# Softmax attention whose results stay transposed, with their shares sent through memory

## What was changed

Results and recalled rows stay transposed: 128 rows for four heads, of which the even heads of a chunk go in one group and the odd heads in the next, so that groups write rows that the other leaves alone. TensorE's transposes after each step, ScalarE's second copy, and the transposes before the projection fall away. The sums of a step's results go by DMA to a 128x16 tile, are inverted and scaled there, stored to memory, and loaded again spread over 16 rows each. The recalled rows are made as 8 matmuls of 512 columns and 2 sets of sums, with the same way through memory for their shares (two loads of 1 MB) in step 0. The keys of groups 2 and 3 are loaded by two of six row sets per step. VectorE copies the maxima's rows one block earlier. Twelve of the sixteen projections go among the work of steps 14 and 15; the last four come behind the last sums, whose shares are made by a matmul with a matrix of ones. The layer norm's first eight tiles are normed behind the last addition.

```diff
-            def rows_of_sums(st):
-                e.wait_ge(s["raw"], st + 2)
-                for q in range(4):
-                    ins = nc.tensor.transpose(bank[4][:, q * P:(q + 1) * P], raw[:, q * P:(q + 1) * P], ident[:])
-                ins.then_inc(s["rt"], 1)
...
-                    elif kt == 2:
-                        if not first:
-                            rows_of_sums(st - 1)
-                        maxima(1)
-                    elif kt == 3:
-                        maxima(1)
-                        e.wait_ge(s["rawT"], st + 1)
-                        weighted_values(g, 0)
-                        weighted_values(g, 1)
-                    else:
-                        weighted_values(g, kt - 2)
-                        maxima(1)
+                        if st == STEPS - 1 and pair == 0:
+                            project(4 + kt // 2, (kt % 2,))
+                    if kt >= 2:
+                        weighted_values(g, kt - 2, st)
+                    elif not first:
+                        weighted_values((st - 1) // BLOCKS, TILES - 2 + kt, st - 1)
+                    maxima(1)
+                    if st == STEPS - 2 and kt >= TILES - 4:
+                        project(kt - (TILES - 4))
...
+            def gather_sums(st):
+                odd = st // BLOCKS % 2
+                e.wait_ge(s["raw"], st + 1)
+                for h in range(HPG):
+                    row = VW * h + (0 if odd else HD)
+                    e.dma_start(cden[VW * h:VW * (h + 1), :], raw[row:row + 1, :]).then_inc(s["cd"], 16)
+            def spread_shares(st):
+                odd = st // BLOCKS % 2
+                e.wait_ge(s["rdo"], st + 2)
+                e.dma_start(share_dram.rearrange("h (q n) -> h q n", n=16), cden).then_inc(s["rdst"], 16)
+                e.wait_ge(s["rdst"], 16 * 8 + 16 * (st + 1))
+                for h in range(HPG):
+                    lo = VW * h + (HD if odd else 0)
+                    e.dma_start(share[odd][lo:lo + HD, :], share_dram[h:h + 1, :].to_broadcast([HD, BLOCK])).then_inc(s["rdl"], 16)
...
             for st in range(STEPS - 1):
                 store_max((st + 1) % 3, st + 1)
+                gather_sums(st)
                 if st + 3 < STEPS:
                     e.wait_ge(s["pv"], (st + 1) * 16)
                     load_queries(st + 3)
-                    if st % BLOCKS == BLOCKS - 1 and st // BLOCKS + 2 < HGROUPS:
-                        load_keys(st // BLOCKS + 2)
+                    g, third = (st + 1) // BLOCKS + 1, (st + 1) % BLOCKS
+                    if st + 1 >= BLOCKS and g < HGROUPS and third < 3:
+                        for i in range(2):
+                            e.wait_ge(s["pv"], (st + 1) * 16 + 2 + 3 * i)
+                            load_keys(g, range(2 * third + i, 2 * third + i + 1))
+                spread_shares(st)
...
             def turn(m, r):
-                maxima(m, range(EARLY if r else 0, 64), r % 3)
+                shares_at = SHARES_AT if r >= 2 else 16
+                maxima(m, range(EARLY - 1, shares_at), r % 3)
                 if r >= 2:
                     denominators(m - 2)
+                else:
+                    recall_denominators()
+                maxima(m, range(shares_at, 64), r % 3)
                 largest(m, r % 3)
-                maxima(m + 1, range(EARLY), (r + 1) % 3)
+                maxima(m + 1, range(EARLY - 1), (r + 1) % 3)
                 rows(m, r % 3)
...
             def combine(st):
                 g, q = st // BLOCKS, st % BLOCKS
+                e.wait_ge(s["rden"], st + 2)
+                nc.gpsimd.tensor_scalar(cden, cden, omg[:, 2 + g:3 + g], None, ALU.mult).then_inc(s["rdo"], 1)
+                e.wait_ge(s["rdl"], 32 + 64 * (st + 1))
+                link(nc.gpsimd.tensor_tensor(tmp, raw, share[g % 2], ALU.mult))
+                cv = comb[:, g // 2, q * BLOCK:(q + 1) * BLOCK]
+                nc.gpsimd.tensor_tensor(cv, cv, tmp, ALU.add).then_inc(s["used"], 1)
...
-            for st in range(STEPS):
+            for st in range(STEPS - 1):
                 combine(st)
                 if st + 2 < STEPS:
                     negated(st + 2)
...
+            def last_part(i):
+                v.wait_ge(s["sden"], i + 1)
+                d, cols = lastden[i % 2], slice(i * P, (i + 1) * P)
+                to = comb[:, CHUNKS - 1, TOKENS - BLOCK + i * P:TOKENS - BLOCK + (i + 1) * P]
+                link(nc.vector.reciprocal(d, bank[i][:, 0:P]))
+                link(nc.vector.scalar_tensor_tensor(out=d, in0=raw[:, cols], scalar=omglast, in1=d, op0=ALU.mult, op1=ALU.mult))
+                nc.vector.tensor_tensor(to, to, d, ALU.add).then_inc(s["last"], 1)
```

More of the change, by code:

```diff
@@ L70 @@
 K_PARTS = [0, 1, 0, 1, 2, 0]
-FEAT = 2
-LATE_FACTORS = (2, 8)
+SPLITS = [(w, b) for w in (1, 0) for b in range(BLOCKS)]
+PBUFS = BLOCKS + 1
+DVE_THIRDS, POOL_THIRDS = (0, 2, 4, 6), (1, 3, 5, 7)
+THIRDS_BEHIND = {2: (0,), 4: (2,), 6: (4,)}
 KEYS_AT = 18
-RECALL_AT = 54
+RECALL_AT = 58
+SHARES_AT = 44
 class Chain:
@@ L278, in layer_norm, with out_norms, out_stats @@
         return (s, base), dve, act, pe, pool
-    def out_stats(v, s_out, at, t, tag):
+    def out_norms(v, t, tag):
+        if tag in followed:
+            followed[tag][1](v, t)
+    def out_stats(v, s_out, at, t, tag, norm=True):
         if tag not in followed or t == 0:
@@ L1188, in softmax_attention @@
         feat = [r.rearrange("p (w u) n -> p w (u n)", w=2) for r in rope]
-        raw, rawT = rope[0][:, 0, :], rope[1][:, 0, :]
+        raw, tmp = rope[0][:, 0, :], rope[0][:, 1, :]
+        share = [rope[1][:, i, :] for i in range(2)]
+        cd2 = rope[1][:, 2, 0:256].rearrange("p (i n) -> p i n", i=8)
+        lastden = [rope[1][:, 3, i * P:(i + 1) * P] for i in range(2)]
         mx = [c(16 * 4).rearrange("p (i k) -> p i k", i=16) for _ in range(3)]
@@ L1211, in softmax_attention @@
         c = Carve()
+        c.at = late
+        wo = c(CHUNKS * DIM).rearrange("p (k e) -> p k e", k=CHUNKS)
+        sum_rows = c(P)
         c.at = k_room
@@ L1264, in load_queries, with load_keys @@
                 for i, part in enumerate(Q_PARTS):
[L1265 to L1271, removed]
+                    e.dma_start(QS[b][HD * i:HD * (i + 1)], own_rows(q_dram[part], g)[:, :, col:col + BLOCK]).then_inc(s_q[b], 16)
+            def load_keys(g, rows=range(6)):
+                for i in rows:
+                    e.dma_start(KS[g % 2][HD * i:HD * (i + 1)], own_rows(k_dram[K_PARTS[i]], g)).then_inc(s_k[g % 2], 16)
             def store_max(b, st):
@@ L1290, in sync @@
-            e.wait_ge(s["qd"], 16 * CHUNKS * (BLOCKS - 1))
+            for n in range(PBUFS, N):
+                store_parts(n)
+            e.wait_ge(s["qd"], 16 * CHUNKS * BLOCKS)
+            e.dma_start(KS[0][STACK:STACK_M].rearrange("r h n -> r (h n)"), a["ones_rows"]).then_inc(s["keyones"], 16)
             e.wait_ge(s["va"], TILES)
-            for ks in KS:
-                e.dma_start(ks[STACK:STACK_M].rearrange("r h n -> r (h n)"), a["ones_rows"]).then_inc(s["keyones"], 16)
             load_queries(1)
@@ L1295, in sync @@
             load_queries(2)
-            e.wait_ge(s["mem"], 1)
+            e.dma_start(KS[1][STACK:STACK_M].rearrange("r h n -> r (h n)"), a["ones_rows"]).then_inc(s["keyones"], 16)
+            load_keys(1)
             e.dma_start(wo, a["Wo_T"].rearrange("(k p) e -> p k e", p=P)).then_inc(s["wo"], 16)
-            load_keys(1)
+            e.dma_start(sum_rows, a["sum_rows"]).then_inc(s["wo"], 16)
             store_max(0, 0)
+            e.wait_ge(s["comb"], 10)
+            for i in range(2):
+                for u in range(4):
+                    e.dma_start(cd2[:, 4 * i + u, :], rows_d[32 * u:32 * u + 8, i, :]).then_inc(s["cd"], 16)
@@ new lines, in sync @@
+            e.wait_ge(s["rdo"], 1)
+            for i in range(2):
+                for u in range(4):
+                    ch, blk = u // 2, 2 * i + u % 2
+                    e.dma_start(recall_dram[8 * ch:8 * ch + 8, blk * BLOCK:(blk + 1) * BLOCK].rearrange("h (q n) -> h q n", q=16),
+                                cd2[:, 4 * i + u, :]).then_inc(s["rdst"], 16)
+            e.wait_ge(s["rdst"], 16 * 8)
+            for ch in range(CHUNKS):
+                e.dma_start(spread[:, ch, :], recall_dram[8 * ch:8 * ch + 8].rearrange("h (o n) -> h o n", o=1)
+                            .to_broadcast([8, HD, TOKENS])).then_inc(s["rdl"], 16)
@@ L1311, in pe, with projected @@
             e.wait_ge(ln["xnT"], ln_base["xnT"] + TILES // 2)
-            for n in range(SPLITS):
-                w, blk = 1 - n // BLOCKS, n % BLOCKS
+            def projected(n):
+                w, blk = SPLITS[n]
                 if n >= 2:
@@ L1321, in pe, with values @@
                 ins.then_inc(s["qk"], 1)
-                values(e, n)
-            for t in range(SPLITS, TILES):
-                values(e, t)
+            def values(t):
+                if t >= 2:
+                    e.wait_ge(s["va"], t - 1)
```

(122 more changed lines are left out.)

260 lines of the change are left out of this document (105 added, 155 removed).

## The computation

```python
q, k, v = (split_heads(q), split_heads(k), split_heads(v))      # q and k after rotary embedding
k_feat = elu(k) + 1.0
memory = einsum('bhsd,bhse->bhde', k_feat, v)
norm_term = k_feat.sum(axis=2)
q_feat = elu(q) + 1.0
mem_out = einsum('bhsd,bhde->bhse', q_feat, memory)
denom = einsum('bhsd,bhd->bhs', q_feat, norm_term)[..., None]
mem_out = mem_out / denom
scores = einsum('bhqd,bhkd->bhqk', q, k) * scale
attn = einsum('bhqk,bhkd->bhqd', softmax(scores, axis=-1), v)
g = sigmoid(gate)
combined = g * mem_out + (1.0 - g) * attn
return combined.transpose(0, 2, 1, 3).reshape(B, S, H) @ Wo.T
```

## Baseline

| | |
|---|---|
| time, median of 3 runs | 1379.08 us (1378.63 to 1380.44) |
| profiled execution: its own time, its span | 1380.57 us, 1378.8 us |
| TensorE busy over the span | 1262.7 us (92%) |
| VectorE busy over the span | 1037.0 us (75%) |
| ScalarE busy over the span | 704.1 us (51%) |
| 680 to 720 us (middle of the steps): PE, DVE, ACT busy of 40 us | 39.79, 38.73, 30.78 us |
| share of the chain that ended last: PE, DVE | 80%, 10% |
| ScalarE's L1556, mean of one (two per key tile) | 1022 ns |
| VectorE's L1629, mean of one (64 per step) | 686 ns |
| weight loads of L1371 waiting for the copy of L1643 | 9.9 us in 14 waits |
| DMA into the keys' buffer, each of 256 KB, issue to landing | 8.8 us |

### Profiler output for the unedited kernel

One profiled execution on the slowest core, in us unless ns is written; L12 is line 12 of the kernel. 1 busy time (PEld: TensorE's weight loads), 2 busy tenths in 40 slices (PEclk: granted clock), 3 DMA queues, 4 the chain that ended last, 5 costly groups with the idle time before them and its releaser, 6 DMA issues.

```text
span 1378.8 us, 32205 instructions
## 1 busy us (share of the span) xinstructions
PE 1262.7 (92%) x13816; PEld 675.0 (49%) x13816; DVE 1037.0 (75%) x2202; ACT 704.1 (51%) x929; POOL 234.6 (17%) x289
## 2 busy tenths in 40 slices
PE   6899889899989588689999999999999999999977
PEld 5454677765448354273444444444344444444254
DVE  7465641864565669699999989999899999997074
ACT  3212012242220334646777777777677777777932
POOL 2421030115000439332000000000000000000012
PEclk9999999999999799699999999999999999999998
DMA  9699054034964004630000040000400000000011
GB/s 344 212 369 379 1 200 175 18 110 150 380 260 145 1 1 134 132 55 2 14 14 2 13 60 14 14 2 14 59 14 2 14 14 14 14 2 2 2 62 62
DMA packets 48783, 119.80 MB, mean 87 GB/s; under 512 B 12444, under 2 KB 41214, under 8 KB 44286
## 3 DMA queue, kind: packets, MB, share of 16 engines
q1 hardware_dynamic: 47108, 112.55, 24.8%
q0 software_dynamic: 1536, 5.24, 1.2%
HBM read 103.92 MB, written 13.65 MB: 85 GB/s over the span
## 4 chain that ended last, share of the span: by engine, by line
PE 80%; DVE 10%; issue 3%; ACT 3%; DMA 2%; POOL 1%; SPq 1%; DVEq 0%; ACTq 0%; POOLq 0%
PE psum L1371 16%; PE psum L1434 15%; PE psum L1410 15%; PE psum L456 6%; PE psum L571 5%; PE psum L472 3%; PE psum L516 3%; DVE area L1629 3%; PE psum L1043 2%; PE psum L538 2%; PE psum L861 2%; ACT area L1556 1%; PE psum L440 1%; PE psum L271 1%; PE psum L872 1%
## 5 line engine op out<-in xcount | busy, mean ns | idle before, releaser
L1629 DVE TENSOR_REDUCE area<-psum 128x1 f32<-128x512 f32 x1024 | 646.4, 686 | 55.4 <-PE psum L1371 43.7
L1556 ACT ACTIVATE area<-psum 128x1024 f32<-128x1024 f32 x512 | 497.2, 1022 | 178.5 <-PE psum L1410 177.5
L1371 PE MATMUL psum<-area 96*32 96x512 bf16 (+1 forms) x3856 | 379.2, 383 | 21.5 <-DVE area L1629 8.5
L1410 PE MATMUL psum<-area 99*32 99x512 bf16 x4096 | 321.4, 381 | 2.7 <-ACT area L1556 2.7
L1434 PE MATMUL psum<-area 128*32 128x512 f32 x2048 | 268.1, 594 | 1.3 <-issue 1.3
L1371 PEld LDWEIGHTS psum<-area 96*32 96x32 bf16 (+1 forms) x3856 | 118.8, 96 | 181.0 <-issue 64.7
L1410 PEld LDWEIGHTS psum<-area 99*32 99x32 bf16 x4096 | 118.3, 97 | 160.2 <-issue 71.0
L1752 POOL TENSOR_TENSOR area<-area 128x16 f32<-128x16 f32 x16 | 3.5, 217 | 605.3 <-DVE area L1650 605.3
L1434 PEld LDWEIGHTS psum<-area 128*32 128x32 f32 x2048 | 68.6, 111 | 56.4 <-issue 13.1
L257 ACT COPY xnT<-psum 128x512 f32<-128x512 f32 x48 | 27.8, 587 | 131.5 <-PE psum L271 131.0
L456 PE MATMUL psum<-xnT,area 128*128 128x512 f32 (+1 forms) x192 | 86.0, 597 | 0.4 <-ACT area L592 0.4
(11 more groups left out here) (221 smaller groups left out, 1375.9 us busy)
## 6 DMA issues: line engine op xcount, KB each, us to landing
area<-in_expert_rows SPq DMA_DIRECT2D x32, 2176.0 KB, 10.0
area<-q_parts SPq DMA_DIRECT2D x96, 64.0 KB, 2.3
area<-k_parts SPq DMA_DIRECT2D x24, 256.0 KB, 8.8
dispatch_table<-xn SPq DMA_DIRECT2D x2, 2048.0 KB, 9.3
area<-in_L_ffn_switch_w SPq DMA_DIRECT2D x16, 256.0 KB, 4.2
k_parts<-area SPq DMA_DIRECT2D x8, 384.0 KB, 3.3
q_parts<-area SPq DMA_DIRECT2D x6, 384.0 KB, 13.3
x_res<-in_L_attn_x SPq DMA_DIRECT2D x4, 512.0 KB, 5.8
```

Source lines behind the costliest of these rows:

```text
L1371: ins = nc.tensor.matmul(bank[5 + (b + j) % 3][r:r + width, :], QS[b][0:STACK, h, qt * P + r:qt * P + r + width], KS[keys % 2][0:STACK, h, ...
L1410: ins = nc.tensor.matmul(bank[h][r:r + VW, :], KS[g % 2][0:STACK_M, h, kt * P + r:kt * P + r + VW], QS[b][0:STACK_M, h, :], start=True, st ...
L1556: nc.scalar.activation(PT[kt % 4][:, 2 * pair:2 * pair + 2, :], psum[:, 2 * pair * 512:(2 * pair + 2) * 512].rearrange("p (h n) -> p h n", ...
L1629: nc.vector.tensor_reduce(mx[r][:, j // 4, j % 4:j % 4 + 1], bank[5 + (r + j) % 3], AX_X, ALU.max).then_inc(s["mxd"], 1)
```

## Forecast, written ahead of the run

TensorE was taken as the bound in the sixteen steps. Gains of 16 us (steps), 5 us (keys' load), 1 us (start) and 4 us (end) sum to 26 us, giving 1353 us, with a range of 1341 to 1369 us.

## Timing with the edit

The kernel now needs 1.1% less time.

The kernel after takes 1364.57 us (median of 4 runs, 1363.0 to 1366.68), against 1379.76 us for the kernel before beside it (4 runs): a ratio of 0.989, 95% interval 0.9872 to 0.9907, or 15 us. The profiled executions differ by 13.9 us (spans of 1378.8 and 1364.9 us).

| piece, from the profiled executions | before, us | after, us | after less before |
|---|---|---|---|
| start of the run to the first reduction of maxima | 565.1 | 566.0 | +0.9 |
| from there to the second copy of rows (start, step 0) | 97.7 | 104.2 | +6.5 |
| 13 intervals between copies (steps 1 to 13) | 567.0 | 544.2 | -22.8 |
| the interval to the last copy (step 14) | 41.9 | 42.4 | +0.5 |
| last copy to ScalarE's copy of the last results (step 15) | 38.6 | 47.2 | +8.6 |

A forecast was written before the change was run, and what follows sets the result against it.

The forecast's parts named there:

- The steps give 16 us: Attention steps: dropping the transposes and copying the maxima's rows one block earlier saves 1.1 us in each of 15 steps, 16 us.
- second bound: Attention steps: VectorE's 64 reductions keep it 38.73 of 40 us busy, so it takes back some of the gain.
- Spreading the keys' load saves 5 us: Keys' loads of 1.5 MB at one go: spreading them removes the halt and slower matmuls behind, saving 5 us.
- At the start, one reduction and part of the recall's arithmetic leave VectorE's chain: 1 us gained: Start of the layer: VectorE has one reduction and part of the recall's arithmetic less to do, saving 1 us.
- Twelve projections move for 4 us: Last two steps: twelve projection tiles, 1.08 us each at the end, move in and cost about 4 us there.
- the end gains 4 us net: End: moved tiles, less their cost and some 5 us for the last four, with eight tiles normed later: 4 us net.
- the sums come late, and TensorE waits 3 us per step: Rival: late sums hold up GpSimd's negation, TensorE waits some 3 us in 14 steps, about 1395 us; slower given 0.07.

## Afterwards

### Why the prediction was right, and where its sum was off

The main cause of the measured outcome is the shorter step. TensorE is full in the attention's steps, and a step was 43.1 us where its sixteen key tiles fill 41.6 us. The change takes it to 41.86 us, 1.24 us less, which is 16 us over the 13 steps (1 to 13) that can be compared. With the four transposes of the results and their copy put back alone, the step was 42.68 us and the kernel took 1377.75 us, level with the kernel before; with the copy of the maxima's rows put back to its later place alone, the step was 42.27 us and the kernel took 1373.5 us. 0.82 and 0.41 us make up 1.23 of the 1.24 us.

- **The steps give 16 us.** Right, in size and in its two parts: 1.1 us in each of 15 steps was counted, 1.24 us in 13 was measured, as step 0 and step 14 got no shorter. That VectorE, as a second bound, would take some back doesn't show: from 670 to 760 us of the kernel after TensorE was busy for all 90 us and VectorE for 87.60. The gain was read from the right place: a step's time less its tiles, and not the transposes' busy time of 0.66 us alone.
- **Spreading the keys' load saves 5 us.** Right in mechanism, somewhat small. The two long steps, 45.0 and 47.8 us, became 41.9 us, 6.6 us in all. With the load in one go put back alone, the same two steps lasted 48.1 and 47.7 us and the kernel took 1374.26 us, some 10 us more. In that run TensorE stood 2.63 us in one of the two steps and 3.31 us in the other with no releaser in the profile, and behind the first halt it ran 6 us at a granted clock of 0.50; there the half clock cost 3 us, so that the halt alone is less than half of that step's 6.2 us. What makes TensorE stand is not shown for certain, but the traces point to its instructions. The Trainium skill, Runtime: NRT & Kernel Launch, section "Instruction fetch mechanics", says that an engine's sequencer fetches its next 16 KiB of instructions through a DMA queue of its own, mostly hidden. The trace agrees with the block's size: the instruction queue moves 16 KB at a time, every 8.4 us. At all four loads in one go, two in the kernel before and two in this run, 15.7 to 17.8 us passed from one of its transfers to the next, and TensorE stood until 1.3 to 1.5 us after the late one had landed; with the load in pieces no two were over 10.2 us apart in the steps, and TensorE didn't stand. So the fetch most likely came late behind the keys. No run delayed it without them.
- **At the start, one reduction and part of the recall's arithmetic leave VectorE's chain: 1 us gained.** This step failed: it cost 6.5 us between the first maxima and the end of step 0 (97.7 us before, 104.2 us after). The sum counted VectorE's work there and not TensorE's. The recall's matmuls grew from 0.46 to 0.87 us each, and with one block of maxima behind each they take TensorE 1.09 us against VectorE's 0.62 us, so that VectorE waits; 5.7 of the 6.5 us are lost there, ahead of the first copy of the maxima's rows. Nor did it count that the recall's sums now travel by DMA while VectorE waits for them in its order. With the recall spread over twice as many blocks alone, 4.7 us came back there but the kernel took 1365.1 us, no less: the wait for the sums grew from 2.20 to 6.79 us. With that and the inversion 16 blocks later, it took 1358.76 us, and 4.3 us of the start's loss were back. So the two together were most of it, and both can be moved with the results still transposed.
- **Twelve projections move for 4 us, and the end gains 4 us net.** The mis-sized term is the 4 us. Step 15 grew by 8.6 us, from 1.98 to 2.47 us per key tile: a tile's other matmuls take TensorE 1.84 us, so that only 0.14 us of the 1.98 were free, and half a projection takes 0.63 us. The work behind the last results shrank by 8.1 us, as the sum had it: twelve tiles of 1.08 us, 13 us, less 5 us for the shares of the last four. With eight projections put back behind step 15 alone the kernel took 1366.77 us, and the last tile was added 0.9 us later: moving those eight was worth 1 to 3 us. With 0.5 us more in step 14 and 0.5 us more in the work behind the layer, the end lost 1.5 us.
- **Or the sums come late, and TensorE waits 3 us per step.** It didn't happen. GpSimd had added the results and then waited 5.47 us for the maxima, and from 640 to 1250 us no matmul shows a wait.

In sum 16.1 + 6.6 - 7.4 (the start with 0.9 us that lie ahead of the layer's first maxima) - 1.5 = 13.8 us between the profiled executions, and 15 us between the medians, against 26 us forecast. 1364.57 us lies within the range given, in its upper part.

### What to carry to other kernels

Read an engine-bound loop's gain as its period less the work that must stay, and check the period again with the part put back alone: that settled the 16 us here. When work is packed into another engine's shadow, count the slack of the engine that gets it, per tile, before calling it free; eight projections in step 15 took 7.8 us there and bought 1 to 3 us. And where an engine waits in its order for something off the main path, take the last two limits away together before judging either: the spread recall alone gave nothing, with the inversion moved too it gave 4 to 6 us.

### What the runs showed of the hardware that was not expected

- With 1.5 MB of keys loaded in one go, which no matmul near it waits for, TensorE stood 2.63 us in one step and 3.31 us in another as the load ended, and the granted clock was 0.50 for 6 us behind the first. The same 1.5 MB in six pieces of 256 KB over three steps show neither. In the kernel before, the same load cost 1.9 us in one step and 4.7 us in another, so that one execution's halt is a poor measure of it.
- The instruction queue moves 16 KB every 8.4 us of the steps. At the four loads in one go its next transfer came 15.7 to 17.8 us after the last, and TensorE stood until 1.3 to 1.5 us after it had landed. That this fetch is the cause fits all four halts and the lack of any elsewhere in the steps; no run separates it from the keys' load.
- The layers ahead of this one, which no edit touches, differ by some us from execution to execution: the first reduction of maxima began between 562.43 and 566.58 us in the eight profiled executions.
